# The output's bias vector computed by TensorE instead of GpSimd, two loads swapped, and the last branch's low parts on one engine

### What does this kernel compute?

```python
def xattn(x, latents, ...):
    xn = _layernorm(x, gamma_media, beta_media)
    ln = _layernorm(latents, gamma_lat, beta_lat)
    q = ln @ Wq + bq
    kv = concatenate([xn, ln], axis=1) @ Wkv + bkv
    ...
    attn = softmax(einsum('bhid,bhjd->bhij', q * DH ** (-0.5), k))
    out = einsum('bhij,bhjd->bhid', attn, v)
    return out.reshape(b, -1, INNER) @ Wo + bo

def ffn(x, ...):
    xn = layernorm(x) * ln_scale + ln_bias
    ...                                    # softmax of xn @ gate_w.T, the two largest of 8, renormalised: w
    out = _swiglu(xf, sWg, sWu, sWd)
    for e in range(NUM_EXPERTS):
        out = out + w[:, e:e + 1] * _swiglu(xf, Wg[e], Wu[e], Wd[e])

x = x + tanh(g_xattn[0]) * xattn(ctx_1024, _layernorm(x), ...)
x = x + tanh(g_ffn[0]) * ffn(_layernorm(x), ...)
```

### Which lines change?

The constant vector is no longer formed by GpSimd (one multiplication of 128x1024 and three halving additions, then one product with a column of ones), but by eight f32 products on TensorE, accumulated in PSUM; they stand after the folds of Wv with Wo and wait until ScalarE has read the transposed media tokens. ScalarE's copies of the sums move behind its conversions of those folds. The load of the second batch is issued ahead of that of Wq. In the feed-forward, the last two turns of VectorE's loop and the last one of GpSimd's are written out, and for the last branch VectorE makes both low parts, where GpSimd made the first.

```diff
@@ -143,8 +143,7 @@
         ident_h = sb("ident_h", [P, P], F16)
-        wo, wo_bv = (pt[:, n, :, :].rearrange("p k q -> p (k q)")[:, 0:2 * INNER].bitcast(F32).rearrange("p (h o) -> p h o", o=P)
-                     for n in range(2))
+        wo = pt[:, 0, :, :].rearrange("p k q -> p (k q)")[:, 0:2 * INNER].bitcast(F32).rearrange("p (h o) -> p h o", o=P)
@@ -188,7 +187,7 @@
         rows_t, cols_ready = sem("rows_t"), sem("cols_ready")
-        q_sums, q_bias_ready, bv_ready = sem("q_sums"), sem("q_bias_ready"), sem("bv_ready")
+        q_sums, q_bias_ready = sem("q_sums"), sem("q_bias_ready")
         ln_bias_ready, gate_ready, sums_ready, sums_copied = (sem("ln_bias_ready"), sem("gate_ready"), sem("sums_ready"),
@@ -220,8 +219,8 @@
             sp.dma_start(wk_t, d["wk_t"]).then_inc(ld_wk, 16)
+            sp.dma_start(x_tok[:, QT:, :], token_tiles(d["x"], 1)).then_inc(ld_x[1], 16)
             sp.dma_start(wq_t, d["wq_t"]).then_inc(ld_wq, 16)
-            sp.dma_start(x_tok[:, QT:, :], token_tiles(d["x"], 1)).then_inc(ld_x[1], 16)
             sp.dma_start(wv_t, d["wv_t"]).then_inc(ld_wv, 16)
@@ -288,18 +287,6 @@
-            pool.wait_ge(cols_ready, 1)
-            pool.wait_ge(ld_wo, 16)
-            bv = cols[:, C_BV:C_BV + HEADS].rearrange("p (h o) -> p h o", o=1)
-            step(pool.tensor_tensor(wo_bv[:, :, :], wo[:, :, :], bv.broadcast_to([P, HEADS, P]), ALU.mult))
-            n = HEADS
-            while n > 1:
-                n //= 2
-                last = pool.tensor_tensor(wo_bv[:, 0:n, :], wo_bv[:, 0:n, :], wo_bv[:, n:2 * n, :], ALU.add)
-                if n > 1:
-                    step(last)
-            last.then_inc(bv_ready, 1)
-
             def high(u, t, p):
@@ -370,9 +357,10 @@
             hidden_low(BRANCHES, BRANCHES % 2)
-            with pool.Fori(0, BRANCHES // 2) as j:
+            with pool.Fori(0, BRANCHES // 2 - 1) as j:
                 for c in range(2):
                     hidden_low(j * 2 + (BRANCHES + c + 1), (BRANCHES + c + 1) % 2)
+            hidden_low(BATCH * BRANCHES - 2, 0)
@@ -435,6 +423,8 @@
             keys_high(2)
+            for half in range(2):
+                fold_high(2 + half, vo_hi, ps_s[1], S_W)
             act.wait_ge(sums_ready, 1)
@@ -442,8 +432,6 @@
             act.activation(o_bias[:, 1:2], o_bias[:, 0:1], ACT.Copy, scale=tanh_g[:, 0:1]).then_inc(act_step, 1)
-            for half in range(2):
-                fold_high(2 + half, vo_hi, ps_s[1], S_W)
             with act.Fori(0, HEADS // PREP) as i:
@@ -833,10 +821,10 @@
-            def hidden_low(u, p, i):
+            def hidden_low(u, p, i, done=None):
                 dve.wait_ge(h_hi_done, u * 2 + i + 1)
                 dve.tensor_tensor(h_lo[:, p, i, :], h_f[:, p, i, :], h_hi[:, p, i, :],
-                                  ALU.subtract).then_inc(h_lo_done[i], 1)
+                                  ALU.subtract).then_inc(done or h_lo_done[i], 1)
@@ -899,10 +887,16 @@
             dve.wait_ge(mix_ready, 2)
-            with dve.Fori(0, BRANCHES // 2) as j:
+            with dve.Fori(0, BRANCHES // 2 - 1) as j:
                 for c in range(2):
...
                     add_branch(j * 2 + (BRANCHES + c), j * 2 + c, 1, [ps_t[(BRANCHES + c) % 2]])
+            hidden(BATCH * BRANCHES - 2, 0, low=[1])
+            add_branch(BATCH * BRANCHES - 3, BRANCHES - 3, 1, [ps_t[1]])
+            hidden(BATCH * BRANCHES - 1, 1, low=())
+            for i in range(2):
+                hidden_low(BATCH * BRANCHES - 1, 1, i, h_lo_done[1])
+            add_branch(BATCH * BRANCHES - 2, BRANCHES - 2, 1, [ps_t[0]])
             add_branch(BATCH * BRANCHES - 1, BRANCHES - 1, BATCH - 1, sum_banks)
@@ -980,11 +974,6 @@
-            pe.wait_ge(bv_ready, 1)
-            pe.matmul(ps_sums[:, 0:1], wo_bv[:, 0, :], ones[:, 0:1], start=True, stop=True)
-            pe.wait_ge(ln_bias_ready, 1)
-            pe.matmul(ps_sums[:, EXPERTS:2 * EXPERTS], ln_bias[:, :], cols[:, C_GATE:C_GATE + EXPERTS],
-                      start=True, stop=True).then_inc(sums_ready, 1)
             tokens(kv_sources[2][0], zc, range(BATCH), CTX)
@@ -994,6 +983,12 @@
                     last.then_inc(fold_ready, 1)
+            pe.wait_ge(kv_f_done, 3)
+            for h in range(HEADS):
+                pe.matmul(ps_sums[:, 0:1], wo[:, h, :], cols[:, C_BV + h:C_BV + h + 1], start=(h == 0), stop=(h == HEADS - 1))
+            pe.wait_ge(ln_bias_ready, 1)
+            pe.matmul(ps_sums[:, EXPERTS:2 * EXPERTS], ln_bias[:, :], cols[:, C_GATE:C_GATE + EXPERTS],
+                      start=True, stop=True).then_inc(sums_ready, 1)
             pe.wait_ge(kv_lo_done, 2)
@@ -1133,7 +1128,7 @@
-            def down(u, e, p, banks, free=True):
+            def down(u, e, p, banks, free=True, lows=None):
@@ -1141,7 +1136,10 @@
                     hi, lo = (bass.ds(e * (2 * INTER) + 2 * W_DOWN + (a * INTER + i * P), P) for a in range(2))
-                    pe.wait_ge(h_lo_done[i], u + 1)
+                    if lows:
+                        pe.wait_ge(*lows[i])
+                    else:
+                        pe.wait_ge(h_lo_done[i], u + 1)
                     for t in range(QT):
@@ -1186,7 +1184,8 @@
-            down(BATCH * BRANCHES - 1, BRANCHES - 1, (BATCH * BRANCHES - 1) % 2, sum_banks, False)
+            down(BATCH * BRANCHES - 1, BRANCHES - 1, (BATCH * BRANCHES - 1) % 2, sum_banks, False,
+                 lows=[(h_lo_done[1], BATCH * BRANCHES + i) for i in range(2)])
```

### What does the profiler show before the change?

The page is one execution under the profiler, slowest core; times in us unless marked ns, Lnnn a source line. Parts: engine busy times, 40 slices in busy tenths (PEclk is TensorE's granted clock), DMA queues, the critical chain, the costliest instruction groups (busy, mean ns, idle before and its releaser), DMA issues.

```text
span 249.8 us, 6599 instructions
## 1 busy us (share of the span) xinstructions
PE 229.8 (92%) x2198; PEld 150.0 (60%) x2198; DVE 220.2 (88%) x503; ACT 162.8 (65%) x305; POOL 98.8 (40%) x125
## 2 busy tenths in 40 slices
PE   7859999879999999999989989879999999999992
PEld 2726344336767767777757667647766666656562
DVE  2897899999999999999999988983889998878785
ACT  2567889658677778777857666654675656665650
POOL 7460000133443334444319633089664931131311
PEclk9997999999999999999999999999999999999999
DMA  6980000058657665666865659545000000100001
GB/s 224 415 363 3 1 1 0 0 119 112 145 134 168 157 137 128 146 146 131 169 125 130 140 116 170 126 95 118 4 0 3 0 0 0 45 0 0 0 0 43
DMA packets 71546, 23.81 MB, mean 95 GB/s; under 512 B 67758, under 2 KB 71015, under 8 KB 71399
## 3 DMA queue, kind: packets, MB, share of 16 engines
q1 hardware_dynamic: 71328, 23.47, 39.2%
q10 hardware_dynamic: 199, 0.09, 0.1%
HBM read 6.26 MB, written 0.52 MB: 27 GB/s over the span
## 4 chain that ended last, share of the span: by engine, by line
DVE 37%; PE 31%; issue 16%; ACT 6%; DMA 4%; POOL 2%; DVEq 2%; ACTq 0%; POOLq 0%
DVE halves L690 12%; DVE w_att L675 6%; DVE x_tok L856 5%; ACT g_hi L545 4%; DVE v_lo L833 4%; PE ps_s L913 4%; PE ps_s L915 4%; PE ps_s L914 4%; PE ps_o L913 3%; DMA pt<-halves 3%; PE ps_o L915 3%; PE ps_o L914 3%; DVE z L596 2%; PE ps_t L913 2%; PE ps_t L914 2%
## 5 line engine op out<-in xcount | busy, mean ns | idle before, releaser
L310 POOL TENSOR_SCALAR halves<-w_att,scaled 128x640 f16<-128x640 f32 x48 | 45.0, 955 | 100.0 <-DVE scaled L684 95.6
L454 ACT ACTIVATE w_att<-w_att,shift 128x589 f32<-128x589 f32 (+1 forms) x64 | 49.8, 780 | 32.0 <-DVE w_att L675 31.9
L690 DVE SCALAR_TENSOR_TENSOR halves<-w_att,scaled,halves 128x640 f16<-128x640 f32 x64 | 58.1, 927 | 1.2 <-POOL halves L310 1.2
L675 DVE TENSOR_SCALAR_CACHE_REDUCE w_att<-ps_s 128x589 f32<-128x589 f32 (+1 forms) x64 | 48.6, 765 | 3.0 <-PE ps_s L915 2.9
L913 PE MATMUL ps_o<-pt,v_hi 128*128 128x128 f16 x256 | 47.7, 220 | 2.1 <-DMA pt<-halves 2.0
L914 PE MATMUL ps_o<-pt,v_hi 128*128 128x128 f16 x256 | 47.3, 219 | 0.0
L915 PE MATMUL ps_o<-pt,v_lo 128*128 128x128 f16 x256 | 47.3, 219 | 0.0
L913 PE MATMUL ps_s<-kv_hi,g_hi 128*128 (+2 forms) x128 | 37.0, 290 | 2.8 <-DVE w_att L675 2.8
L914 PE MATMUL ps_s<-kv_lo,g_hi 128*128 (+2 forms) x128 | 36.9, 289 | 0.0
L540 ACT ACTIVATE v_hi<-ps_s 128x512 f32<-128x512 f32 x36 | 21.5, 597 | 22.0 <-PE ps_s L915 21.8
L915 PE MATMUL ps_s<-kv_hi,g_lo 128*128 (+2 forms) x128 | 31.1, 289 | 0.0
(11 more groups left out here) (170 smaller groups left out, 495.4 us busy)
## 6 DMA issues: line engine op xcount, KB each, us to landing
w_s<-in_w_ffn SPq DMA_DIRECT2D x1, 3456.0 KB, 15.1
pt<-halves SPq DMA_TRANSPOSE x64, 2.8
x_tok<-in_x SPq DMA_DIRECT2D x2, 256.0 KB, 4.5
w_att<-in_wk_t SPq DMA_DIRECT2D x1, 512.0 KB, 4.6
w_att<-in_wq_t SPq DMA_DIRECT2D x1, 512.0 KB, 5.7
w_att<-in_wv_t SPq DMA_DIRECT2D x1, 512.0 KB, 6.8
pt<-in_L_xattn_Wo SPq DMA_DIRECT2D x1, 512.0 KB, 7.4
out<-x_tok SPq DMA_DIRECT2D x1, 256.0 KB, 2.5
```

Of the source, the lines that this page charges most:

```text
L310: pool.tensor_scalar(halves[:, p, t, :, 0, :], probs[:, p, t, :, :], scaled[:, p * QT + t:p * QT + t + 1], 1.0, ALU.mult, ALU.mult).then_i ...
L454: act.activation(e, e, ACT.Exp, scale=-1.0, bias=shift[:, c], accum_out=denom[:, c]).then_inc(exp_done, 1)
L675: dve.tensor_scalar(w_att[:, bass.ds((p * QT + t) * PADDED, KEYS)], ps_s[bank][:, 0:KEYS], -EXP_SCALE, None, ALU.mult, ALU.min, accum_out= ...
L690: dve.scalar_tensor_tensor(halves[:, p, t, :, 1, :], probs[:, p, t, :, :], scaled[:, p * QT + t:p * QT + t + 1], halves[:, p, t, :, 0, :], ...
```

### How long did it take before?

| quantity | before |
|---|---|
| time, median of 3 runs | 250.6 us (250.48 to 250.61) |
| the profiled execution: time / span | 251.57 us / 249.8 us |
| TensorE (PE) busy | 229.8 us (92%) |
| VectorE (DVE) busy | 220.2 us (88%) |
| ScalarE (ACT) busy | 162.8 us (65%) |
| GpSimd (POOL) busy | 98.8 us (40%) |
| mean granted TensorE clock | 0.993 |
| granted clock by slice of 6.2 us, in tenths | 9997999999999999999999999999999999999999 |
| chain that ended last | VectorE 37%, TensorE 31%, issue 16%, ScalarE 6%, DMA 4%, GpSimd 2% |

### Did it help?

The kernel now needs 0.9% less time.

| quantity | kernel before | changed kernel |
|---|---|---|
| median of 21 executions each, on the same chips | 251.38 us | 249.04 us |
| lowest and highest | 250.48 to 252.93 us | 247.75 to 250.80 us |
| ratio of the times | | 0.991 (95% interval 0.9884 to 0.9936) |
| the profiled execution: time / span | 251.57 / 249.8 us | 249.82 / 248.0 us |

The change makes the kernel faster by 0.9%, 2.3 us by the medians. The 21 executions of the changed kernel fall into two groups: ten at 247.75 to 248.63 us, all with a mean granted clock of 0.997 or more, and eleven at 249.04 to 250.80 us, all at 0.993 or less. The profiled one is of the second group. The 21 of the kernel before have a median 0.8 us above its first three, 250.6 us.

A forecast was written before the change was run, and what follows sets the result against it. The prediction took TensorE's wait for VectorE's slow standardisation as the limit at the start; 3.2 us there plus 0.3 us at the end made 3.5 us, 250.6 to 247.1 us, 8 times in 10 between 246.0 and 248.5 us.

The forecast's parts named there:

- contention: Start, second batch: VectorE and GpSimd contend for access; standardisation returns from 4.71 to about 1.1 us, VectorE 3.6 us earlier.
- 3.2 us net on the start: End of the first batch's queries: about 3.8 us gained, less 0.6 us charged for TensorE's bias products.
- The term for the clock: Start, TensorE's matmuls after its idle time: clock no longer lowered there, a further 1.6 us gained.
- the prediction had 1.6 us: Start without the clock term: TensorE's idle 2.28 us ahead of the second batch's transposes goes, less 0.6 us for new products.
- without that idle time I expect the clock to hold: Start: without TensorE's 2.28 us idle ahead of the second batch's transposes, its clock stays up, worth 1.6 us.
- The end of the kernel: Last branch: VectorE's two subtractions take about 1.3 us, the first starting while ScalarE still converts; 0.3 us gained.
- The swapped loads: Start: second batch arrives earlier, but VectorE takes it up only after the folds; counted as nothing.
- The attention carries it to the end unchanged: Attention after the start: passes the 3.2 us net gain on to the kernel's end without loss.

### Why the prediction had the right mechanism and too large a gain

The prediction was 247.1 us, a gain of 3.5 us on 250.6 us, within 246.0 to 248.5 us. Measured were 249.04 us and a gain of 2.3 us on 251.38 us: the right direction, but outside the range.

**The main cause of the gain is that GpSimd no longer works beside VectorE's standardisation of the second batch.** The prediction read the 4.71 us of that standardisation, against 1.11 us for the first batch, as contention. That held. In all three traces with GpSimd's bias vector it took 4.07 to 4.71 us and ended with GpSimd's last addition, within 0.1 us; in all five with TensorE's it took 1.10 or 1.11 us. With the bias vector put back on GpSimd in the changed kernel, and seven added products on both sides, the start took 43.88 us for 41.34 us (a fall of the clock at 18 us in the first is in that). The medians of those two kernels were level all the same (251.42 and 251.32 us), because the faster start was followed by a slower attention, so the cause is shown for the start and not by a whole kernel's time. The Trainium skill, "SBUF — State Buffer", section "SBUF: two separate sides", says that GpSimd shares a pair of ports with VectorE, when VectorE is in a mode that uses two ports or has two inputs in SBUF, and that one of them holds the pair for a whole instruction while the other is blocked. The trace agrees in what it shows: VectorE's operations are back at their usual length from 16.51 us, when GpSimd's addition ended. The mode itself no run here shows.

**The size of the gain at the start was right where the clock held.** The prediction put 3.2 us net on the start. From the landing of the first load to the first reciprocal the kernel before took 44.76 us, the changed kernel with the loads in the old order 41.34 us at the full clock: 3.4 us. The term for the clock (1.6 us for the matmuls at half clock from 18.9 us) can be read alone: with seven products of zeros added at its start the kernel before had no such fall, and took 30.32 us from the context's standardisation to the reciprocal, against 31.97 us with the fall, 1.65 us. Without the fall on either side, kernel before and changed kernel with those seven products stand at 42.80 and 41.34 us, so removing GpSimd's work, less TensorE's eight new products (1.91 us), is worth 1.5 us; the prediction had 1.6 us.

**The step that failed: "without that idle time I expect the clock to hold".** The fall at 19 us went, but in the profiled execution the clock fell during the folds of Wq with Wk instead, after TensorE had idled 1.62 us ahead of the first transposes. The transposes took 1.10 us for 0.60 us and the folds 3.19 us for 1.95 us, and the start stage 42.97 us for 41.34 us, 1.6 us more. So the start gave 1.8 us (44.76 to 42.97 us) where 3.2 us were forecast. A second fall at 52.2 us cost 0.4 us in the attention, where one unit took 8.47 us for 8.05 us. The prediction took the one fall that its trace showed for the only one that could be. Eleven of the 21 executions carry a lower mean clock and are 2.3 us slower than the other ten (medians 250.37 and 248.06 us). With the gap filled and the number of TensorE's instructions kept, all four executions were at 248.27 to 248.93 us. That this one gap makes all eleven slow was seen in one profile and borne out by four executions, so it is likely and not settled: the fall at the start costs 1.6 us of those 2.3 us, and two of the four, like two of the faster executions with Wq loaded first, are fast at a mean clock of 0.991 or 0.993, so what counts is where the clock falls.

**Whether the kernel before hides such falls** was not tried alone and is open. There the standardisation of the second batch ended when GpSimd did, so in three traces a start later by up to 0.9 us (12.78 for 11.87 us) moved its end by 0.3 to 0.4 us only, and that could hide a late start. Its executions do not agree on it. Of 35 in one set, 16 at a mean clock of 0.984 to 0.986 and 17 at 0.991 to 0.993 took the same (means 251.5 and 251.4 us); of 12 in another, six at 0.984 to 0.986 took 251.9 us and six at 0.990 or more 250.7 us.

**The base.** 250.6 us was the median of three executions; over 21 the kernel before stands at 251.38 us. The forecast difference on that base is 247.9 us, and the ten executions of the changed kernel with the clock held have a median of 248.06 us.

**The end of the kernel** was forecast to give 0.3 us. The stage after the attention took 87.2 us in two kernels with the old end, 86.7 to 86.8 us in six with the new one: 0.5 us. The two subtractions on VectorE together took 1.29 us (forecast 1.3 us), and the first started early enough that TensorE's last down product began 1.41 us after the start of ScalarE's last two conversions, for 1.91 us: the term was right in kind and 0.2 us too small.

**The swapped loads** were counted as nothing. Nothing speaks against it: with Wq first again the ratio to the kernel before was 0.9929 (0.9892 to 0.9966) for 0.991, with the same two groups of executions, and the start at the full clock took 41.34 us in either order (in the swapped one with seven products added).

**"The attention carries it to the end unchanged"** held here (114.46 us for 114.16 us, 0.4 us of it the second fall), but not by itself. One warm-up product cut in eight pieces, 14 TensorE instructions more with the same columns, took the changed kernel from 249.04 to 252.54 us. The instruction fetches then came 1.3 to 3.2 us earlier near 113 and 137 us, in part because the attention itself began 1.6 us earlier, and hit DMA transposes: TensorE waited 6.5 us for them in place of 2.6 us, and the attention took 116.52 us in place of 114.46 us. The change itself also adds 14 TensorE instructions. That only one of its four fetches in that stretch hit (one wait of 1.21 us, where the kernel before has none above 0.62 us) was luck, which the prediction did not weigh.

### What carries over to other kernels?

A slow VectorE operation that ends exactly when a GpSimd one ends points to GpSimd as the cause, but it is not worth its whole excess: of 3.6 us, 1.5 us were left once the clock was equal and TensorE's new products were paid. Look also at what the slow operation may have hidden, as a gap of an engine ahead of it can be on the path afterwards. Name all of TensorE's idle gaps where the clock can fall, not only the one where it fell in the trace at hand. And before a small difference is credited to an edit, compare the stages that the edit didn't touch: a few instructions more can move the instruction fetches onto the transfers and cost more than the edit brings.

### What did the runs show of the hardware?

- An instruction fetch of 16 KB that falls into a DMA transpose delays it: landing after 4.8 us where 2.7 us is usual, and TensorE waited 1.39 us. In the stretch from 113 to 150 us the fetches are about 12 us apart. With 14 TensorE instructions more at the start of the program the first of them came 3.2 us earlier, 1.6 us of it with the attention's own start. The Trainium skill, "Runtime: NRT & Kernel Launch", section "Instruction fetch mechanics", says that each engine's instructions are refilled in 16 KiB blocks of 256 instructions and that crossing a block's border is mostly hidden. The size agrees with the trace for one of its two queues of fetches, 11 of 16 KB; the other's are of 8 KB. Hidden they were not here, where their shift made the attention 2.1 us longer.
- TensorE's granted clock fell to 1.2 GHz in some executions and, by their mean clock of 1.0, not in others of the same kernel, after idle gaps of 1.6 us (the changed kernel) and 2.3 us (the kernel before). In the kernel before with seven products more at its start, the gap at that second place was 1.4 us and the clock stayed at 2.4 GHz; with GpSimd's bias vector in the changed kernel it was 1.6 us and the clock fell. Ahead of the first transposes the gap was 1.1 us in the kernel before and 0.9 us in the changed kernel with Wq loaded first, and the clock held.
- The first load lands between 3.72 and 4.71 us after the span's start, a spread of 1.0 us, beside a gain of 2.3 us.
